# The maxima of two attention stages move to another bank ring, and their loads to another queue

### What is the reference?

```python
# layer 0, the dense path of the feed-forward (causal), beside a router of 8 experts
scores = jnp.einsum('bqhd,bkhd->bhqk', q, k) / np.sqrt(hd)
scores = jnp.where(causal, scores, jnp.finfo(scores.dtype).min)
attn = jax.nn.softmax(scores, axis=-1)
o = jnp.einsum('bhqk,bkhd->bqhd', attn, v)
...
probs = jax.nn.softmax(xt @ router_w, axis=-1)
topw, topi = jax.lax.top_k(probs, K)
...
# layer 1, the grouped attention: each token sees its own class (pos or not) and the 5 registers
pos = sim > 0.9
logits = jnp.einsum('bqhd,bkhd->bhqk', q * scale, k)
x_pos = masked_attn(pos)
x_neg = masked_attn(~pos)
reg_out = (x_pos[:, :REG] + x_neg[:, :REG]) * 0.5
```

### Which lines change?

The slot in which the maxima are turned moves from the ring of the scores to the ring of the turned scores, which now counts its slots one bank at a time; the scores alternate between their two groups throughout. SyncE starts the loads of the maxima of all quads but the first, each ahead of the stack load of three quads later. Within a step the values come ahead of the turn. At the start of `ga` SyncE stores and loads the class rows earlier among its stacks; in `da` the router's matmuls are spread over the first eight steps, and the copy of its logits goes from before the steps to step 10. The diff, cut to its core (lines with # name the place):

```diff
-    ring, turn_slot = [], {}
+    st_ring, st_slot, turn_slot = [], {}, {}
     for step in range(STEPS + S_LAG):
-        if step < STEPS:
-            ring.append(("scores", step + 1))
+        t = step - S_LAG
+        if t >= 0:
+            for par in range(2):
+                st_slot[t, par] = len(st_ring)
+                st_ring.append(("scores", 2 * t + par + 1))
         if step % 8 == 1 and 8 < step < STEPS + 8:
-            turn_slot[step // 8 - 1] = len(ring)
-            ring.append(("maxima", step // 8))
-    score_bank = [2 * (n % S_GROUPS) for n, (what, _) in enumerate(ring) if what == "scores"]
-    score_slot = [n for n, (what, _) in enumerate(ring) if what == "scores"]
+            turn_slot[step // 8 - 1] = len(st_ring)
+            st_ring.append(("maxima", step // 8))
+
+    def st_bank(slot):
+        return ST_BANK + slot % ST_BANKS
...
# SyncE's queue
+                    def load_maxima(u):
+                        sp.wait_ge(m_ready, u + 1)
+                        for par in range(2):
+                            sp.dma_start(qst[64 * par + KS:64 * par + KT, u % NBUF, :, :],
+                                         mrows[6 * par:6 * par + 6, u % 2, :]).then_inc(m_loaded[u % 2], 16)
-                    for u in range(NBUF):
-                        write_quad(u)
-                        if u:
-                            load_stack(u - 1)
-                    load_stack(NBUF - 1)
+                    write_quad(0)
+                    write_quad(1)
+                    load_stack(0)
                     if front:
                         front.store_classes(sp)
-                        for u in range(NBUF):
+                    write_quad(2)
+                    load_stack(1)
+                    if front:
+                        front.wait_stored(sp)
+                        load_classes(0)
+                        load_classes(1)
+                    write_quad(3)
+                    for u in range(2, NBUF):
+                        load_stack(u)
+                        if classes:
                             load_classes(u)
                     for b in range(1, B):
                         write_parts(b)
-                    for u in range(NBUF, QUADS):
-                        load_stack(u)
-                        if classes:
-                            load_classes(u)
+                    for u in range(1, QUADS):
+                        load_maxima(u)
+                        if u + NBUF - 1 < QUADS:
+                            load_stack(u + NBUF - 1)
+                            if classes:
+                                load_classes(u + NBUF - 1)
...
# TensorE
-                    if gates:
-                        gates.route(pe)
...
-                    def wait_ring(slot):
-                        if slot >= S_GROUPS:
-                            what, n = ring[slot - S_GROUPS]
-                            pe.wait_ge(maxed if what == "scores" else m_ready, n)
+                    def wait_bank(slot):
+                        if slot >= ST_BANKS:
+                            what, n = st_ring[slot - ST_BANKS]
+                            pe.wait_ge(exped if what == "scores" else m_ready, n)
...
                     def scores(step):
...
-                        wait_ring(score_slot[step])
+                        if step >= S_GROUPS:
+                            pe.wait_ge(maxed, step - S_GROUPS + 1)
...
                     def turn_maxima(u):
                         pe.wait_ge(split4, u + 1)
-                        wait_ring(turn_slot[u])
+                        wait_bank(turn_slot[u])
+                        if front and u == 0:
+                            pe.wait_ge(front.out_copied, 1)
...
                     def scores_t(t):
...
-                        if t >= 1:
-                            pe.wait_ge(exped, 2 * t - 1)
                         q0 = first_query(kt)
                         for par in range(2):
+                            wait_bank(st_slot[t, par])
...
+                        if 0 <= t - V_LAG < STEPS:
+                            values(t - V_LAG)
                         if step % 8 == 1 and step // 8 - 1 in turn_slot:
                             turn_maxima(step // 8 - 1)
-                        if 0 <= t - V_LAG < STEPS:
-                            values(t - V_LAG)
                         if front and step < S_LAG:
                             front.registers_pe(pe, step)
+                        if gates and step < ROUTE_STEPS:
+                            gates.route(pe, step)
...
# ScalarE
-                    def load_maxima(u):
-                        act.wait_ge(m_ready, u + 1)
+                    def load_first_maxima():
+                        act.wait_ge(m_ready, 1)
                         for par in range(2):
-                            act.dma_start(qst[64 * par + KS:64 * par + KT, u % NBUF, :, :],
-                                          mrows[6 * par:6 * par + 6, u % 2, :]).then_inc(m_loaded[u % 2], 16)
+                            act.dma_start(qst[64 * par + KS:64 * par + KT, 0, :, :], mrows[6 * par:6 * par + 6, 0, :])\
+                                .then_inc(m_loaded[0], 16)
...
                             copy_maxima(step // 8 - 1)
-                            load_maxima(step // 8 - 1)
+                            if step // 8 == 1:
+                                load_first_maxima()
...
# VectorE
-                    if gates:
-                        next(chain)
...
-                        if gates and step >= GATE_STEP:
+                        if gates and (step == LOGIT_STEP or step >= GATE_STEP):
                             next(chain, None)
...
# gate_programs
-    def route(self, pe):
+    def route(self, pe, step):
         pe.wait_ge(self.g.weights_loaded[3], 16)
-        for n in range(self.tiles):
+        for n in range(2 * step, 2 * step + 2):
```

More of the change, by code:

```diff
@@ L525, in attention_stage @@
     S_LAG, V_LAG = 13, 3
-    GATE_STEP = 24
+    GATE_STEP, ROUTE_STEPS, LOGIT_STEP = 24, 8, 10
     def first_query(kt):
@@ L729, in scores @@
                             rows = slice(64 * par, 64 * par + KS)
-                            last = nc.tensor.matmul(g.ps[:, score_bank[step] + par, 0:keys],
+                            last = nc.tensor.matmul(g.ps[:, 2 * (step % S_GROUPS) + par, 0:keys],
                                                     qst[rows, u % NBUF, pr, bass.ts(qt, 128)],
@@ L738, in mask_scores @@
                         for par in range(2):
-                            bank = score_bank[step] + par
+                            bank = 2 * (step % S_GROUPS) + par
                             for j in range(4):
@@ L747, in turn_maxima @@
                         pe.wait_ge(split4, u + 1)
-                        wait_ring(turn_slot[u])
+                        wait_bank(turn_slot[u])
+                        if front and u == 0:
+                            pe.wait_ge(front.out_copied, 1)
                         for qt in range(QT):
-                            last = nc.tensor.matmul(g.ps[0:12, 2 * (turn_slot[u] % S_GROUPS), bass.ts(qt, 128)],
+                            last = nc.tensor.matmul(g.ps[0:12, st_bank(turn_slot[u]), bass.ts(qt, 128)],
                                                     mparts[:, u % 2, qt, :, :, :].rearrange("p a n r -> p (a n r)"),
@@ L759, in scores_t @@
                             pe.wait_ge(m_loaded[u % 2], 32 * (u // 2 + 1))
-                        if t >= 1:
-                            pe.wait_ge(exped, 2 * t - 1)
                         q0 = first_query(kt)
                         for par in range(2):
+                            wait_bank(st_slot[t, par])
                             rows = slice(64 * par, 64 * par + KT)
-                            last = nc.tensor.matmul(g.ps[:, ST_BANK + (2 * t + par) % ST_BANKS, q0:T],
+                            last = nc.tensor.matmul(g.ps[:, st_bank(st_slot[t, par]), q0:T],
                                                     kst[rows, u % NBUF, pr, bass.ts(kt, 128)],
@@ L830, in _ @@
                             join(JOIN_STEP[step])
-                        if gates and step == S_LAG:
+                        if gates and step == S_LAG - 1:
                             pe.wait_ge(gates.copied, 1)
@@ L872, in exponentials @@
                             nc.scalar.activation(pt[:, (4 * u + kt) % SLOTS, 2 * pr + par, q0:T],
-                                                 g.ps[:, ST_BANK + (2 * t + par) % ST_BANKS, q0:T], ACT.Exp)\
+                                                 g.ps[:, st_bank(st_slot[t, par]), q0:T], ACT.Exp)\
                                 .then_inc(exped, 1)
@@ L879, in copy_maxima @@
                             act.wait_ge(m_loaded[u % 2], 32 * (u // 2))
-                        nc.scalar.activation(mrows[:, u % 2, :], g.ps[0:12, 2 * (turn_slot[u] % S_GROUPS), :], ACT.Identity)\
```

(14 more changed lines are left out.)

### What does the profiler show before the change?

One profiled execution on the slowest core, in us unless ns is written; L12 is line 12 of the kernel. 1 busy time (PEld: TensorE's weight loads), 2 busy tenths in 40 slices (PEclk: granted clock), 3 DMA queues, 4 the chain that ended last, 5 costly groups with the idle time before them and its releaser, 6 DMA issues. The chain is left out here.

```text
span 1347.8 us, 35730 instructions
## 1 busy us (share of the span) xinstructions
PE 1129.5 (84%) x14748; PEld 565.2 (42%) x14748; DVE 833.1 (62%) x1316; ACT 730.6 (54%) x1439; POOL 331.8 (25%) x664
## 2 busy tenths in 40 slices
PE   5987788777777999568999999999978866888886
PEld 2332333323323444235766666766745333222221
DVE  3997136766653333336776776776736366888884
ACT  4201453666653222546676676776754362788884
POOL 1543021333320333014422324222204413000000
PEclk8998776999997999779999999999999887899999
DMA  4000007111005330033102102010110022311100
GB/s 179 1 0 0 1 21 227 39 39 38 27 3 105 82 62 1 0 120 41 11 8 17 9 8 18 9 11 7 10 8 1 0 54 90 120 39 39 39 15 32
DMA packets 134480, 51.62 MB, mean 38 GB/s; under 512 B 103904, under 2 KB 126448, under 8 KB 133680
## 3 DMA queue, kind: packets, MB, share of 16 engines
q1 hardware_dynamic: 133744, 48.95, 15.5%
q10 hardware_dynamic: 576, 0.39, 0.1%
HBM read 33.12 MB, written 15.81 MB: 36 GB/s over the span
## 5 line engine op out<-in xcount | busy, mean ns | idle before, releaser
L1952 DVE TENSOR_REDUCE re_nmax<-ps 128x1 f32<-128x512 f32 x256 | 159.0, 684 | 88.6 <-PE ps L1720 88.6
L1863 ACT ACTIVATE re_p<-ps,re_nmax 128x512 f32<-128x512 f32 x256 | 158.9, 688 | 89.9 <-DVE re_nmax L1952 89.9
L964 DVE TENSOR_REDUCE ga_nmax<-ps 128x2 f32<-128x1024 f32 x128 | 149.8, 1219 | 28.4 <-PE ps L730 28.3
L872 ACT ACTIVATE ga_pt<-ps 128x512 f32<-128x512 f32 x256 | 139.2, 598 | 38.3 <-issue 22.0
L1741 PE MATMUL ps<-const,re_p 128*128 128x128 f32 x1024 | 145.3, 281 | 8.0 <-ACT re_p L1863 5.2
L964 DVE TENSOR_REDUCE da_nmax<-ps 128x2 f32<-128x256 f32 (+3 forms) x128 | 103.7, 822 | 46.9 <-PE ps L741 45.3
L872 ACT ACTIVATE da_pt<-ps 128x512 f32<-128x512 f32 (+3 forms) x256 | 97.6, 438 | 60.8 <-PE ps L765 35.4
L1741 PEld LDWEIGHTS ps<-const,re_p 128*128 128x128 f32 x1024 | 108.8, 141 | 36.7 <-ACT re_p L1863 25.3
L1869 ACT ACTIVATE re_pT<-ps 128x512 f32<-128x512 f32 x128 | 76.3, 597 | 28.2 <-PE ps L1741 19.7
L784 PE MATMUL ps<-ga_pt,ga_v 128*9 128x256 f32 x1024 | 81.4, 386 | 10.1 <-ACT ga_osum L892 10.1
L1972 DVE COPY re_pT<-ps 128x512 f32<-128x512 f32 x128 | 82.3, 685 | 10.2 <-PE ps L1741 9.4
(11 more groups left out here) (390 smaller groups left out, 1993.3 us busy)
## 6 DMA issues: line engine op xcount, KB each, us to landing
ex_gates<-gates_scratch SPq DMA_DIRECT2D x4, 2048.0 KB, 14.4
da_qst<-da_stacks SPq DMA_DIRECT2D x32, 96.0 KB, 2.3
da_kst<-da_stacks SPq DMA_DIRECT2D x32, 96.0 KB, 2.3
ga_qst<-ga_stacks SPq DMA_DIRECT2D x32, 96.0 KB
ga_kst<-ga_stacks SPq DMA_DIRECT2D x32, 96.0 KB
da_stacks<-da_qkparts SPq DMA_DIRECT2D x6, 384.0 KB, 3.3
ga_stacks<-ga_qkparts SPq DMA_DIRECT2D x6, 384.0 KB, 2.9
weights<-in_weights SPq DMA_DIRECT2D x1, 2048.0 KB, 8.0
```

The lines of the kernel that those rows point to most:

```text
L872: nc.scalar.activation(pt[:, (4 * u + kt) % SLOTS, 2 * pr + par, q0:T], g.ps[:, ST_BANK + (2 * t + par) % ST_BANKS, q0:T], ACT.Exp)\
L964: nc.vector.tensor_reduce(nmax[:, u % 2, :, pr, qt], g.ps[:, score_bank[step]:score_bank[step] + 2, 0:keys_of(qt)], AX.X, ALU.max, negate= ...
L1863: nc.scalar.activation(p[:, QUAD_ORDER[idx], :], g.ps[:, S_BANK + QUAD_ORDER[idx], :], ACT.Exp, bias=nmax[:, s % 2, idx:idx + 1]).then_inc ...
L1952: nc.vector.tensor_reduce(nmax[:, s % 2, idx:idx + 1], g.ps[:, S_BANK + quad, :], AX.X, ALU.max, negate=True).then_inc(maxed, 1)
```

### What were the times without the change?

| what | value |
|---|---|
| time, median of 3 | 1348.95 us (1347.19 to 1350.35) |
| the profiled execution's own time | 1349.48 us |
| its span | 1347.8 us |
| TensorE matmul busy | 1129.5 us (84%) |
| VectorE busy | 833.1 us (62%) |
| ScalarE busy | 730.6 us (54%) |
| GpSimd busy | 331.8 us (25%) |
| granted TensorE clock, mean | 0.931 |
| DMA queue q1 (SyncE's) | 48.95 MB, 15.5% of 16 engines' span |
| DMA queue q10 (the loads of the maxima, from ScalarE's queue) | 0.39 MB, 0.1% |

### Did it help?

Run time went down by 3.2%.

The changed kernel takes 1306.74 us (1304.37 to 1307.68); the kernel before, on the same chip, 1349.47 us (1347.19 to 1350.35). The ratio is 0.9683, with a 95% interval of 0.9665 to 0.9702: 42.7 us less. The profiled execution took 1307.34 us and spans 1305.6 us, 42.2 us less than the span before, so the two traces can be set against each other stretch by stretch.

What follows compares the result with a forecast made beforehand. The prediction took VectorE to bound ga after the change and TensorE's in-order chain to bound da's step. Gains of 16 us in ga, 21 us in da and 2 us at ga's start sum to 39 us, so 1310 us, range 1294 to 1331.

Steps and rivals of the forecast that it cites:

- the forecast's first step: In both stages, da and ga, no engine is saturated; engines hand over step by step and all pause once a quad.
- The term for ga: In ga, VectorE becomes the bound and 1.15 of its 1.4 us idle a quad go, over some 14 quads: 16 us.
- The term for da: In da, TensorE's 1.07 us wait for ScalarE goes, freed scores add tenths: 1.4 us a quad, 15 quads, 21 us.
- the 2 us forecast: At ga's start, class rows stored and loaded earlier; of the first scores' 6.55 us wait, 2 us were counted.
- The rival mechanism: On SyncE's in-order queue, maxima loads arrive 2 us late in 30 quads: 60 us lost, 1370 us; chance of slower 0.06.

### Why was the prediction right?

Forecast were 1310 us in a range of 1294 to 1331; measured were 1306.74 us. Direction and size held, and so did the two causes that were named: the stop of ScalarE while it starts loads, and the turned maxima among the score groups. That the sum comes within 3 us is partly luck, since its terms were off by more, in both directions.

**The main cause is that ScalarE no longer starts the loads of the maxima.** Moving the loads alone to SyncE's queue, with everything else as before, took the kernel to 1318.59 us, 29.2 us under the kernel before beside it. Moving everything but the loads took it to 1362.68 us, slower than before. ScalarE spent about 1.5 us a quad on the two issues in both traces where it has them, 30 quads in the two stages that lost them. The Trainium skill, DMA: Bandwidth & Descriptors, section "Issuing engines are not separate DMA queues", says that starting DMAs on several engines "will only save the time on the sequencer it takes to initiate the DMA, which is usually small relative to the DMA itself". The runs agree with the first half, since the 29.2 us are less than the 45 us that 30 quads of 1.5 us make; but the time is not small here: the two issues take 1.46 us of the 2.7 us between their start (297.35 us) and the turned scores that waited for their data (300.05 us).

**That no engine is saturated, the forecast's first step, was nearly wrong for ga.** In the kernel before, ScalarE was busy for 123.75 of the 150.23 us of 13 quads of ga, and 18.9 us were its own issue: together 95%, while its busy time alone, which doesn't count the issue, looked like 82%. The rest were waits for TensorE, some 0.57 us a quad. It was mainly ScalarE that set the quad of 11.54 us. So taking the maxima out of the score groups could not help there by itself: with ScalarE still issuing, a quad at full clock takes 11.46 us.

**The term for ga, 16 us, was too small.** The forecast was that VectorE becomes the bound, which held, and that 1.15 of its 1.4 idle us a quad go, over 14 quads. Measured are 1.54 us a quad over 14 quads, 21.6 us: VectorE's idle time in 13 quads fell from 18.2 to 1.4 us, and its maxima, now back to back, took 118.9 instead of 121.4 us. With the loads moved and the maxima still turned among the score groups, a quad takes 10.54 us; the other ring brings the rest, to 10.00. It removes the 0.49 us for which VectorE waited for scores behind the turn, a wait that could matter only when ScalarE was no longer the bound.

**The term for da, 21 us, was somewhat too large.** The forecast was that TensorE's 1.07 us wait for ScalarE goes and that the freed scores give some tenths more, 1.4 us a quad over 15. The wait did go: over the whole of da it fell from 15.4 to 0.3 us. Measured are 1.29 us a quad over 14 quads, 18.0 us, and some 1.2 us of that belong to one quad of the kernel before that ran partly at the lower clock (11.59 us where its neighbours take 10.4); the stage's start lost 2.4 us. Of the 1.29 us the loads bring 1.10 to 1.15, and the ring with what else changed the rest. Two things were missing. The router inside the first steps, for which nothing was counted, costs there: with it made at once again, the second copy of the maxima came 3.5 us earlier, though the whole kernel's time did not tell the two apart. And TensorE now waits a little for the loads to land.

**The start of ga was worth more than the 2 us forecast, as far as one trace of each kernel tells.** The first scores' wait for the class rows fell from 6.55 to 1.08 us, and some of that was given back to a wait of 2.18 us for GpSimd in the register chain. From the first matmul of that chain to the second copy of maxima in ga, 54.3 us became 50.3. With only the loads moved there were 53.8, and with the new start but the old ring 50.3; the three other kernels with the new start have 51.1 to 51.3. So the new start and orders bring some 2.5 to 3.5 us of it. The whole stretch from the last copy in da to the second in ga is 4.9 us shorter; the rest lies ahead of that matmul, in the end of da and in stages that the change doesn't touch.

**The rival mechanism is real, but small.** The fear was loads that land late behind SyncE's other work, 2 us in each of 30 quads. The waits are there in da, some 0.25 us in a quad and 2.7 us in all for the loads that moved; with an earlier turn they are gone, and a quad takes 9.13 us instead of 9.27. In ga they are 0.2 us in all.

By stretches, what was misjudged pulls in both directions (ga +5.6 us, from da's end to the start of ga +2.9, da with its start -5.4) and leaves 3 us.

### What carries over to other kernels?

Count an engine's own "issue" idle with its busy time: in ga ScalarE looked 82% busy and was 95% taken. Starting DMAs from another queue can then be worth up to the issue time, but only until the next bound: of 1.45 us a quad the move brought 0.94 in ga by itself, and 1.54 together with the slot that had held VectorE. An engine need not be full for this to pay: in da ScalarE was busy for 98.60 of 147.87 us, and the move alone still brought 1.10 us a quad, because TensorE, in order, waited for it once a quad. A shared buffer that delays a second engine is worth removing only together with the first engine's stop: here the two parts together, with the new orders and starts, brought 42.7 us, the loads alone 29.2, and everything but the loads lost 14.5. After such a move look for the wait that takes its place, here a load that lands a few tenths late.

### What did the runs show of the hardware that was not expected?

With the maxima in the ring of the turned scores and ScalarE starting the loads, the granted clock of TensorE was between 0.64 and 0.85 in 9 of 14 quads of da: part of the quad ran at the lower of its two levels, 1.2 instead of 2.4 GHz. A quad of 10.45 us at full clock took 12.27 us at 0.72 and 13.31 us at 0.64, for the same work. The order in such a quad, in TensorE's timeline of this kernel:

```profile
303.04 0.23 PE L777 MATMUL ps<-da_qst,da_kst 51*128 51x128 bf16 x1 [1.43 <-ACT da_pt L886]
...
303.31 0.60 PE L796 MATMUL ps<-da_pt,da_v 128*9 128x256 f32 x8
...
305.38 0.90 PE L796 MATMUL ps<-da_pt,da_v 128*9 128x256 f32 x8
```

TensorE stood for 1.43 us, waiting for ScalarE, then worked at full clock, and behind that eight matmuls of the same form took 0.90 instead of 0.60 us. The two other long quads looked at show the same order, with stops of 1.45 and 1.43 us that end at 314.44 and 359.04 us. But the quad from 324.10 to 334.54 us has the same stop of 1.43 us and took 10.44 us at a clock of 1.00, so the stop does not settle it, and what tips it is open. In the kernel before, whose stop is 1.07 us, one quad of 14 in da shows the lower clock (11.59 us at 0.85); in the changed kernel, where that stop is gone, no quad stands out (9.04 to 9.48 us). That the stop brings the lower clock is thus suggested and not shown. What is shown is its price: the quads with the lower clock account for some 17.5 us of this kernel, more than the 14.5 us by which it was slower than the kernel before.
